# A causal mask added on TensorE: how many identity columns each piece moves

## The edit

Each piece `i` of the mask moves only the columns 32i to 32i+31 of `place4[:, i]` and writes only those 32 columns of the diagonal tile. The weights, the number of instructions and the flags stay as they are: `start` is set for `i == 0` alone.

```diff
@@ -3002,7 +3002,9 @@
                     for i in range(4):
                         for j in heads:
                             rows = slice(32 * j, 32 * j + 32)
-                            pe.matmul(A[:, j, t * P:(t + 1) * P], cmask[rows, i, :], place4[rows, i, :], start=(i == 0), stop=False, skip_group_check=True)
+                            at = t * P + 32 * i
+                            pe.matmul(A[:, j, at:at + 32], cmask[rows, i, :], place4[rows, i, 32 * i:32 * i + 32], start=(i == 0), stop=False,
+                                      skip_group_check=True)
                     for j in heads:
```

## What the kernel has to compute

```python
scores = jnp.einsum('bhqd,bhkd->bhqk', q, k) / math.sqrt(HD)
causal = jnp.tril(jnp.ones((Sx, Sx), dtype=bool))
scores = jnp.where(causal, scores, -jnp.inf)
aw = jax.nn.softmax(scores, axis=-1)
...
aw = aw[:, :, 0] - lam * aw[:, :, 1]
attn = jnp.einsum('bhqk,bhkd->bhqd', aw, v) * (1.0 - LAMBDA_INIT)
```

## Baseline

| | |
|---|---|
| time before, median of 3 | 3782.04 us (3776.05 to 3787.09) |
| profiled execution, time | 3774.38 us |
| profiled execution, span | 3772.7 us |
| PE (matmul), busy in the span | 3491.0 us, 93% |
| DVE (VectorE) / ACT (ScalarE), busy | 2461.2 us, 65% / 2298.2 us, 61% |
| mask matmuls (L3005), first and last start | 1023.7 and 1416.9 us |

### Its profile

One profiled execution on the slowest core, in us unless ns is written; L12 is line 12 of the kernel. 1 busy time (PEld: TensorE's weight loads), 2 busy tenths in 40 slices (PEclk: granted clock), 3 DMA queues, 4 the chain that ended last, 5 costly groups with the idle time before them and its releaser, 6 DMA issues. The chain is left out here.

```text
span 3772.7 us, 125069 instructions
## 1 busy us (share of the span) xinstructions
PE 3491.0 (93%) x52653; PEld 2410.6 (64%) x52653; DVE 2461.2 (65%) x5471; ACT 2298.2 (61%) x4664; POOL 1746.3 (46%) x1846
## 2 busy tenths in 40 slices
PE   7996999999799996999999999999999997869996
PEld 4664455544466664777677777777777775747775
DVE  4446455520466664778777777778777875648985
ACT  2323555532445554777677777777777775448886
POOL 2003000000121124777677777777777773257773
PEclk9997999999899998999999999999999998889998
DMA  1000000010000001221221221211221221121110
GB/s 27 2 3 25 1 1 1 1 32 0 8 2 2 2 2 53 79 50 47 76 50 49 77 51 48 79 49 48 78 50 47 50 50 30 35 76 27 25 25 21
DMA packets 156331, 130.10 MB, mean 34 GB/s; under 512 B 53592, under 2 KB 146304, under 8 KB 154880
## 3 DMA queue, kind: packets, MB, share of 16 engines
q1 hardware_dynamic: 155776, 122.09, 12.6%
HBM read 31.93 MB, written 3.54 MB: 9 GB/s over the span
## 5 line engine op out<-in xcount | busy, mean ns | idle before, releaser
L1073 PE MATMUL t_wa<-t_w_qkv,t_resid 128*128 128x512 f32 x1152 | 583.6, 607 | 22.5 <-DMA t_scales<-in_L_ffn_k_scale 19.2
L1028 POOL TENSOR_TENSOR t_ra<-t_ra,t_rb 128x512 f32<-128x512 f32 x192 | 244.3, 1272 | 183.2 <-DVE t_rb L1353 183.2
L1335 DVE TENSOR_REDUCE t_ssq<-t_sq 128x8 f32<-128x512 f32 x384 | 260.7, 679 | 60.5 <-ACT t_sq L1224 60.5
L1224 ACT ACTIVATE t_sq<-t_wa 128x512 f32<-128x512 f32 x384 | 226.8, 591 | 107.5 <-PE t_wa L1073 107.5
L3110 DVE TENSOR_REDUCE a_nmax<-a_A 128x2 f32<-128x1024 f32 (+3 forms) x256 | 206.1, 822 | 126.7 <-PE a_A L3008 124.4
L1073 PEld LDWEIGHTS t_wa<-t_w_qkv,t_resid 128*128 128x128 f32 x1152 | 187.4, 196 | 109.9 <-issue 94.3
L1390 DVE TENSOR_REDUCE t_nmax<-t_S 128x8 f32<-128x512 f32 x192 | 132.0, 687 | 191.3 <-PE t_S L1095 189.2
L1111 PEld LDWEIGHTS t_T<-ident,t_ra 128*128 128x128 f32 x1536 | 182.1, 141 | 113.1 <-issue 104.0
L1025 POOL TENSOR_TENSOR t_ra<-t_ra,t_rb 128x512 f32<-128x512 f32 x192 | 244.6, 1274 | 15.1
L3103 POOL TENSOR_SCALAR_AFFINE_SELECT a_pt<-a_pt 128x512 f32<-128x512 f32 x128 | 80.0, 637 | 368.6 <-ACT a_pt L3083 368.6
L3083 ACT ACTIVATE a_pt<-a_B 128x512 f32<-128x512 f32 (+1 forms) x384 | 176.6, 528 | 118.2 <-PE a_B L3019 118.2
(11 more groups left out here) (505 smaller groups left out, 9843.2 us busy)
## 6 DMA issues: line engine op xcount, KB each, us to landing
t_vw<-t_vn SPq DMA_DIRECT2D x768, 66.0 KB, 2.0
t_vw<-t_vn SPq DMA_DIRECT2D x672, 33.0 KB, 2.3
t_w_qkv<-in_L_ffn_Wqkv SPq DMA_DIRECT2D x6, 1536.0 KB, 6.6
t_v<-t_vn SPq DMA_DIRECT2D x56, 132.0 KB, 2.3
t_vw<-t_nothing SPq DMA_DIRECT2D x96, 33.0 KB, 2.3
t_w_o<-in_L_ffn_Wo SPq DMA_DIRECT2D x6, 512.0 KB
f_h<-t_L_ffn_h_w SPq DMA_DIRECT2D x2, 1024.0 KB, 7.0
t_w<-in_L_ffn_W SPq DMA_DIRECT2D x6, 341.0 KB
```

The source lines that it names most:

```text
L1028: pool.tensor_tensor(ra[:, ahead % 2, 0], ra[:, ahead % 2, 0], rb[:, ahead % 2, 0], ALU.add).then_inc(q_added.sem, 1)
L1073: pe.matmul(bank, resid[:, b, lo:lo + P], w_qkv[:, l % 2, at:at + 512], start=True, stop=True).then_inc(wa_up.sem, 1)
L1224: act.activation(sq[:, r].rearrange("p h d -> p (h d)"), wa[:, WA[kind], :], ACT.Square).then_inc(squared.sem, 1)
L1335: v.tensor_reduce(ssq[:, n % 2, 8 * r:8 * r + 8, 0], sq[:, r], X, ALU.add).then_inc(summed.sem, 1)
```

## Timing with the edit

Run time stayed within half a per cent, down by 0.43%.

The changed kernel took 3764.85 us (median of 7, 3756.53 to 3768.82), before beside it 3781.78 us (median of 7): a ratio of 0.9957, 95% interval 0.9943 to 0.9971, that is 16.3 us less (11.0 to 21.6). Measured a second time, beside twelve new runs of before, the same code gave 0.9972 (0.9962 to 0.9983), 10.6 us less. The profiled execution spans 3767.1 us, 5.6 less than before's, at a mean granted clock of 0.961 against 0.963.

A forecast was written before the change was run, and what follows sets the result against it. TensorE was taken as the engine the others wait for in the third attention's score loop. Masks shorter by 31 us over 256 scores, two thirds kept, about 20 us, gave 3763 us, from 3746 to 3780.

The forecast's parts named there:

- Columns, not weight loads or issue, pace a wide mask: In the third attention's score loop, most of a mask's 0.24 us is streaming: four steps of about 60 ns.
- strongest rival: Issue and weight loads pace a mask's sixteen instructions; nothing is saved and the time ends at 3784 us; no own chance.
- A mask of about 0.12 us after: On TensorE, load and issue hold a step near 30 ns, so a mask falls from 0.24 to about 0.12 us.
- Two thirds of the 31 us reach the end: Of 31 us saved over 256 scores, about 20 us shorten the kernel; TensorE waits more often for reductions.
- faster by over 0.3%: Outcome for the whole kernel's time, given a chance of 0.69.
- within 0.3%: Outcome for the whole kernel's time, within 0.3% of before, given a chance of 0.27.
- Outside this stage nothing moves: Beyond the third attention's score loop, a stretch of some 394 us, the kernel's time stays unchanged.

## Afterwards

### Why the prediction was right, and which term was off

**The main cause.** The time fell because a mask on TensorE became shorter, from 0.234 us to 0.114 us a score by the starts in the traces, 31 us over 256 scores, and because 9.3 us of that reached the end of the stretch that they lie in (393.2 to 383.9 us, and 383.6 in a second execution). With the masks left out altogether the stretch shortened by 17.7 us. The whole time fell by 16.3 us (11.0 to 21.6) in the first series of runs and by 10.6 us (6.4 to 14.4) in the second.

**Columns, not weight loads or issue, pace a wide mask: right.** The prediction read the 0.24 us of a mask as four steps of streaming, and named as its strongest rival that a mask's sixteen instructions, eight loads and eight matmuls, are paced by their issue and loads, which would have saved nothing. A step is one of the four pieces, for both heads. With the same instructions and loads a step took 56 ns at 128 columns, 29 at 64 and 25 at 32.

**A mask of about 0.12 us after: right in size.** The prediction expected load and issue to hold the step near 30 ns, and the mask at 0.12 us; measured were 25 ns and 0.114 us, 12 ns a step above what 32 columns take at the granted clock of 1.00 (2.4 GHz). Whether load or issue holds it there, no run separates. By the Trainium skill, "TensorE: Matmul & The Clock Gate", section "Wait — 56ns, not 53.3ns?", starts at full clock lie N/2.4 ns and about 2.5 apart and never closer than about 25 ns. The trace agrees at all three widths (56, 29 and 25 ns a step) for the starts of one head, which has its own 32 rows of the array; the two heads of a step start only 2 to 7 ns apart.

**Two thirds of the 31 us reach the end: wrong, the term that was mis-sized.** The prediction kept 20 us. In the stretch 9.3 us arrive, three tenths. It had the right reason, a faster TensorE waits more often for others, but gave it a third of the saving, where it takes seven tenths. It was worked out from the engine's share and not along one unit, that is one round of eight scores. In a round that carries no projections of a later sequence (no fills), which took 11.52 us, three gates stand in the way, places where TensorE must wait for another engine whatever it saved. The masks of scores 2 and 3 start some 0.05 us behind the 1.22 us reductions of the scores two before. Score 5 stands in TensorE's order behind a chunk (matmuls of keys x queries for another unit) that needs a PSUM bank from which ScalarE is still copying. The maxima of scores 6 and 7 wait for VectorE's finishing of the unit before. What is left are the masks of scores 0, 3 and 5, and each brings 0.09 of its 0.12 us, as the Q·K part behind it takes 0.03 us longer: three times 0.09 is the 0.27 us that the round lost.

The runs bear this out. With the masks of scores 4, 6 and 7 alone narrow, such a round took 11.53 us as before and the kernel 0.9994 of before (0.9982 to 1.0006). With the other five narrow it took 11.25 us, the whole gain of such a round, and the kernel 0.9975 (0.9963 to 0.9988). With VectorE's finishing cut short, narrowing took 0.37 us off the round instead of 0.27, which is four masks instead of three. That score 5 hangs on ScalarE's copy was read from the two timelines, and no run removed the copy. In the twelve rounds with fills the gates lie elsewhere: there the masks of scores 4, 6 and 7 alone brought 0.15 us of the 0.28 or so that all eight brought, and what holds back the rest was not tested.

**The time: 3763 forecast, 3764.85 measured.** That it came out so close is in part luck. The two thirds were twice too much for the stretch, 20 us against 9.3, and the forecast started from 3782.04 us for the kernel before, where later series had medians of 3777.93 and 3776.11. (From 3782.04 its 20 us lead to 3762, not 3763.) The changed kernel took 3764.85 and 3764.21 us. The chances were set on "faster by over 0.3%": the first series gave 0.43% and the second 0.28%, which would have been "within 0.3%". The stretch's 9.3 us lie inside the second series' interval (6.4 to 14.4) and just outside the first's (11.0 to 21.6). "Outside this stage nothing moves" can't be settled below some 5 us: the intervals reach some 4 to 5 us to either side, and two profiled executions of the changed code differ by 9.9 us in span, with stretches 0.3 apart. What the first series has beyond the stretch stays open; nothing in the traces accounts for it.

### What to carry to other kernels

- When an operation of an in-order engine gets shorter, walk one round of the loop in both timelines, list the start of each step against a fixed point, and see where the difference between the columns stops growing. At each such place look for the engine that TensorE waits for there. Here eight savings of 0.12 us became 0.27 us in a round of 11.5.
- A moving operand that is mostly zeros (a slice of an identity) costs its columns all the same, 56 ns a step at 128 against 29 at 64: move only those that can be non-zero. Below 64 columns little is left to gain, 29 against 25 ns a step; fewer instructions would be the next thing to try, which no run here did.
- Judge a change of some tenths of a per cent by the length of the stretch that it touches, which repeated to 0.3 us, and by several series of runs; a single pair of spans says little. The median of the unchanged kernel alone moved from 3781.78 to 3776.11 us between series.

### What the runs showed that was not expected

- Leaving the masks out gave the same share as narrowing them, 29% and 28% of a unit's saving. A gate that follows TensorE's own output (the copy, the reduction) moves along with it and swallows the same masks each time, so it doesn't close as TensorE gets faster. In a unit without fills it is three masks of eight that count, and of each some three quarters (0.09 of 0.12 us, 0.18 of 0.234).
- A shorter mask made the Q·K matmuls behind it slower to finish: for a score of three key tiles (score 3) the starts of its first and last Q·K matmul lie 0.38 us apart with 128 columns, 0.41 with 32 and 0.43 with no mask. No run shows why.
- The first of the four steps is longer than the others by 10 ns at 128 columns and by 14 ns at 32 (66 and 39 ns), at the same weights and count of instructions.
- Where fills run, the masks that a unit without fills swallows do count: those of scores 4, 6 and 7 brought half of such a unit's gain.
